# Attention masks added to the position bias on GpSimd instead of multiplied into the scores on TensorE

## The chip, the cores and the metric

The kernel runs on one core of one Trainium2 chip. The metric is the device time of one launch in microseconds (us). Five engines work side by side and meet through semaphores: TensorE (PE; its weight loads are PEld), VectorE (DVE), ScalarE (ACT), GpSimd (POOL) and SyncE (SP), which here issues the DMAs.

## The reference, cut to what matters

The program is four layers over `x` of shape (2, 1024, 256), each with a first part and an expert or product-key part. In layers 0 and 2 the first part is attention with 16 query heads of 64, one shared key and value head, a null key and a position bias per head. For batch b, head h, row i and columns j <= i:

```python
sim = q[b,h,i] . k[b,j] + bias[h,i,j]      # masked where mask[b,j] says so or j > i
p   = softmax([null_sim, sim])             # the null key comes first
out = p[0] * null_v + p[1:] @ v[b]
```

The bias depends on the head and not on the batch; the mask depends on the batch and not on the head.

## The kernel before

The kernel runs phase after phase with a barrier between them. The change is in `core_phase`, which runs twice, for layer 0 and layer 2, and which computes the three lines above from stored q, k and v.

Rows go in 8 tiles of 128. A unit is one head of one row tile of one batch; its width W is 128 times the row tile's number plus one, since later columns are not wanted. A quad is four units (four heads of one tile). `units` writes the order out: for each pair index p (0 to 3) and each group g of four heads come 16 units: a long quad (tile 7 - p, `s = 0`) and a short quad (tile p, `s = 1`) of batch 0, then the same of batch 1. The widths of a long and a short quad's tile always add up to 9 x 128. One core phase has 64 quads, 256 units. Each engine walks the same list, and each of its stages may lag some units behind.

What each engine does for a unit:

- SP loads the bias of a unit into `bias[s][h]` (L633 waits until VectorE has used the slot). A slot serves both batches, so 8 loads go out for 16 units.
- GpSimd stages queries once a quad: it copies the null scores (`nsn`, L646), and for each half hp rounds the queries (L652, `hi`) and subtracts (L655, `lo`), so that `khi` and `klo` products give float32 accuracy. Each `lo` waits for its `hi` (L654). `nsn` waits for VectorE's `diff` of two quads earlier.
- TensorE (`scores`) fills `ps_s`: it multiplies the identity by the key mask `km` (L675) and by the mask with the diagonal `dm` (L678, the last 128 columns), both bf16, which puts mask values into PSUM, then adds the `khi` and `klo` products (L681). Units wider than 512 are split in the middle, one half per PSUM bank. Later it transposes the probabilities (L689, L694), multiplies by v (L714) and turns the output back (L724).
- VectorE (`negated`, L748) takes score plus bias, negates, and keeps the row minimum; for batch 0 it waits for the bias load. It also copies half of the transposes (L756), and per quad makes `diff` (L765), `tot` (L772), `rinv` (L774), `nvp` (L775), `ot` (L782) and the output `qo` (L785).
- ScalarE takes exponentials (L812), the other transposes (L804), `oT` (L799) and `p0` (L820).

Semaphores are counted by `Steps`: `after(name, t)` is the count at which step `name` of round `t` is done. Some waits need a `sem_inc` between, named `waited` in the lists.

Of the kernel before, what the change touches and what calls it, by code (L numbers as in the profile page):

```python
# [19 lines left out]
F32 = mybir.dt.float32  # L20
# [5 lines left out]
ALU = mybir.AluOpType  # L26
# [3 lines left out]
P = 128  # L30
B, S, D = 2, 1024, 256
T = B * S
NT = T // P
TB = S // P
KD = D // P
H, DH = 16, 64
# [6 lines left out]
BANK = 512  # L43
# [469 lines left out]
def core_phase(nc, pool, c, att, bias_src, bias_made=None):  # L513
# [9 lines left out]
    G = NP // 2  # L523
    LONG, SHORT = TB, TB // 2
    PAIRS = TB // 2
    with Phase(nc, pool) as ph:
        stage = ph.sb("stage", [P, 2, 2, 2, P], F32R)
        bias = (ph.sb("bias_l", [P, 4, LONG * P]), ph.sb("bias_s", [P, 4, SHORT * P]))
# [3 lines left out]
        nsn = ph.sb("nsn", [P, 2, 4])  # L532
# [11 lines left out]

        bias_in = [[ph.sem() for _ in range(4)] for _ in range(2)]
        sp_b = ph.sem()
        gp_s = ph.steps("null hi0 waited0 lo0 hi1 waited1 lo1")
        pe_s = ph.steps("scores", 8)
        dve_s = ph.steps("waited neg", 8)
        act_s = ph.steps("exp", 8)  # L550
# [50 lines left out]
                    if w < lag:  # L601
                        fn(Slot(PAIRS - 1, G - 1, w - lag + 16))

        def halves(x):

            return [(0, x.W)] if x.W <= BANK else [(0, x.W // 2), (x.W // 2, x.W)]

        def scored(x):

            u = x.h % 2  # L610
            if x.W <= BANK:
                return ps_s[:, u, 0:x.W]
            return ps_s[:, u, :].rearrange("p (a n) -> p a n", a=2)[:, :, 0:x.W // 2]

        def spans(x, buf):
            v = buf[x.s][:, x.h, 0:x.W]
            return v if x.W <= BANK else v.rearrange("p (a n) -> p a n", a=2)

        def place(h):
            return slice((h % 2 * 2 + h // 2) * P, (h % 2 * 2 + h // 2 + 1) * P)  # L620

        @block.sync
        def _(sp):
            if bias_made is not None:
                sp.wait_ge(bias_made, 16)
            for p in range(PAIRS):
                with sp.Fori(0, G) as g:
                    for s in range(2):
                        for h in range(4):
                            x = Slot(p, g, s * 4 + h)  # L630

                            sp.wait_ge(dve_s.sem, dve_s.after("neg", x.n - 8))
                            sp.sem_inc(sp_b, 1)  # L633
                            sp.dma_start(bias[s][:, h, 0:x.W], bias_src(g * 4 + h, x.qt)).then_inc(bias_in[s][h], 16)

        @block.gpsimd
        def _(gp):
            gp_s.open(gp)

            def queries(x):  # L640
                if x.h:
                    return
                s, quad, tile = x.s, x.quad, x.b * TB + x.qt

                gp.wait_ge(dve_d.sem, dve_d.after("diff", quad - 2))
                gp.tensor_copy(nsn[:, s], att["nsn"][:, tile, bass.ds(x.g * 4, 4)]).then_inc(gp_s.sem, 1)  # L646

                gp.wait_ge(pe_s.sem, pe_s.after("scores", quad * 4 + 3 - 8))
                for hp in range(2):
                    own, other = slice(hp * DH, (hp + 1) * DH), slice((1 - hp) * DH, (2 - hp) * DH)  # L650
                    q_t = att["qo"][own, tile, bass.ds(x.g * 2, 2), :]
                    gp.tensor_copy(stage[own, s, hp], q_t).then_inc(gp_s.sem, 1)  # L652
                    gp.wait_ge(gp_s.sem, gp_s.after(f"hi{hp}", quad))
                    gp.sem_inc(gp_s.sem, 1)  # L654
                    gp.tensor_tensor(stage[other, s, hp], q_t, stage[own, s, hp].bitcast(F32),  # L655
                                     ALU.subtract).then_inc(gp_s.sem, 1)
                    gp.wait_ge(gp_s.sem, gp_s.after(f"lo{hp}", quad))

            units(gp, (0, queries))

        @block.tensor
        def _(pe):
            for s in (pe_s, pe_t, pe_u, pe_v, pe_o):
                s.open(pe)

            def scores(x):
                u, W, b = x.h % 2, x.W, x.b
                if x.h == 0:
                    pe.wait_ge(gp_s.sem, gp_s.after("lo1", x.quad))
                pe.wait_ge(dve_s.sem, dve_s.after("neg", x.n - 2))  # L670
                for j, (lo, hi) in enumerate(halves(x)):
                    at = j * BANK
                    diagonal = P if hi == W else 0
                    if hi - lo > diagonal:
                        pe.matmul(ps_s[:, u, at:at + hi - lo - diagonal], c["ident16"][:], att["km"][:, b, lo:hi - diagonal],  # L675
                                  start=True, stop=False, skip_group_check=True)
                    if diagonal:
                        pe.matmul(ps_s[:, u, at + hi - lo - P:at + hi - lo], c["ident16"][:], att["dm"][:, b * S + W - P:b * S + W],  # L678
                                  start=hi - lo == P, stop=False, skip_group_check=True)
                    for part in ("khi", "klo"):  # L680
                        ins = pe.matmul(ps_s[:, u, at:at + hi - lo], stage[:, x.s, x.h % 2, x.h // 2, :],  # L681
                                        att[part][:, b * S + lo:b * S + hi], start=False, stop=part == "klo", skip_group_check=True)
                ins.then_inc(pe_s.sem, 1)

            def transposes(x):
                pe.wait_ge(act_s.sem, act_s.after("exp", x.n))
                pe.wait_ge(act_t.sem, act_t.after("first", x.n - 1))
                for k in range(min(4, x.qt + 1)):
                    ins = pe.transpose(ps_pt[:, 0, k * P:(k + 1) * P], prob[x.s][:, x.h, k * P:(k + 1) * P], c["ident"][:])  # L689
                ins.then_inc(pe_t.sem, 1)  # L690
                if x.s == 0:
                    pe.wait_ge(dve_t.sem, dve_t.after("second", x.long - 1))
                    for k in range(4, x.qt + 1):
                        ins = pe.transpose(ps_pt[:, 1, (k - 4) * P:(k - 3) * P], prob[0][:, x.h, k * P:(k + 1) * P], c["ident"][:])  # L694
                    ins.then_inc(pe_u.sem, 1)

            def first_values(x):
                if x.h:
                    return

                pe.wait_ge(dve_o.sem, dve_o.after("ot", x.quad - 2))
                pe.wait_ge(act_t.sem, act_t.after("first", x.n + 3))
                values(x, 0, min(4, x.qt + 1))

            def second_values(x):
                if x.h or x.s:
                    return
                pe.wait_ge(dve_t.sem, dve_t.after("second", x.long + 3))
                values(x, 4, x.qt + 1)

            def values(x, first, end):
                for k in range(first, end):
                    for hp in range(2):
                        ins = pe.matmul(ps_o[hp * DH:(hp + 1) * DH, x.s, 0:2 * P], att["v"][:, x.b * TB + k, :],  # L714
                                        pT[x.s][:, k, hp * 2 * P:(hp + 1) * 2 * P], start=(k == 0), stop=(k == x.qt))
                if end == x.qt + 1:
                    ins.then_inc(pe_v.sem, 1)

            def turned_back(x):
                if x.h:  # L720
                    return
                pe.wait_ge(act_o.sem, act_o.after("oT", x.quad))
                for p in range(2):
                    ins = pe.transpose(ps_o[:, x.s, (2 + p) * P:(3 + p) * P], oT[:, x.s, p * P:(p + 1) * P], c["ident"][:])  # L724
                ins.then_inc(pe_o.sem, 1)

            units(pe, (0, scores), (9, first_values), (11, second_values), (12, turned_back), (4, transposes))

        @block.vector
        def _(dve):  # L730
# [3 lines left out]
            def negated(x):  # L734
                s, h = x.s, x.h
                if h == 0:
                    dve.wait_ge(gp_s.sem, gp_s.after("null", x.quad))

                if s == 0:
                    dve.wait_ge(pe_u.sem, pe_u.after("second", x.long - 4))  # L740
                else:
                    dve.wait_ge(pe_t.sem, pe_t.after("first", x.n - 8))
                if x.b == 0:
                    dve.wait_ge(bias_in[s][h], (x.pair + 1) * 16)
                dve.wait_ge(dve_s.sem, dve_s.after("neg", x.n - 1))
                dve.wait_ge(pe_s.sem, pe_s.after("scores", x.n))
                dve.sem_inc(dve_s.sem, 1)  # L747
                dve.tensor_tensor_reduce(out=spans(x, prob), in0=scored(x), in1=spans(x, bias), scale=-1.0,  # L748
                                         scalar=nsn[:, s, h:h + 1], op0=ALU.add, op1=ALU.min,
                                         accum_out=nmax[:, s, h:h + 1]).then_inc(dve_s.sem, 1)  # L750

            def second_blocks(x):
# [1723 lines left out]
```

## Time and profile before

| | us |
|---|---|
| median of 3 runs (lowest, highest) | 3416.87 (3411.93, 3421.95) |
| profiled execution, its own time | 3417.07 |
| profiled execution, span of its records | 3415.3 |
| core phase of layer 0, first staging to last output | 537.6 |
| core phase of layer 2, first staging to last output | 541.5 |
| TensorE busy in these two | 528.2 and 530.3 |
| GpSimd busy in these two | 158.3 and 156.7 |

The rows below come from one profiled execution. Busy time is the union of an engine's instruction records; records of TensorE overlap, so the sum over its groups is more than its busy time. "Idle before" is the time for which the engine stood still before instructions of the group, with what ended it.

### The profile page before, as it was taken

The page shows a single profiled execution, that of the slowest core. Times are in us where ns is not written, and L with a number is a line of the kernel's source. Part 1 is how long each engine was busy: PE and PEld are TensorE (multiplying, and loading weights), DVE is VectorE, ACT ScalarE, POOL GpSimd, SP SyncE. Part 2 cuts the span into 40 slices and gives each one's busy share as a digit, 9 for nine tenths or more (in the row PEclk, how much of TensorE's full clock was granted, in tenths as well). Part 3 has the DMA queues.
Part 4 walks back from the last instruction along what each step waited for, and adds up shares of the span by engine and source line. Part 5 has one row for each costly group of instructions (what it writes and reads, how often), then busy time and mean ns, then how long its engine had stood idle before and what let it go on. Part 6 is the DMA issues. An engine that isn't in the chain of part 4 may idle for free. (4 is left out here: it accounts for less than half of the span.)

```text
span 3415.3 us, 59080 instructions
## 1 busy us (share of the span) xinstructions
PE 2576.9 (75%) x16218; PEld 2002.9 (59%) x16219; DVE 1609.9 (47%) x4408; ACT 1409.2 (41%) x3317; POOL 778.5 (23%) x1016
## 2 busy tenths in 40 slices
PE   5799999983972732694469999998599998262596
PEld 2467777673972631463236677777577777152585
DVE  3477766541122233122676776664588882124011
ACT  2466667631220421231336666674345442132121
POOL 0122323212013033003122232331333320304101
PEclk9999999995986965897789999999899999595798
DMA  3122221103831835212002222220200000471785
GB/s 104 36 76 74 65 84 64 48 15 115 323 69 50 268 101 229 93 57 70 26 9 75 84 64 76 77 62 14 71 1 1 0 1 10 133 234 50 271 317 178
DMA packets 146045, 315.58 MB, mean 92 GB/s; under 512 B 22006, under 2 KB 97142, under 8 KB 139488
## 3 DMA queue, kind: packets, MB, share of 16 engines
q1 hardware_dynamic: 133600, 281.91, 24.6%
q0 software_dynamic: 12288, 31.83, 3.3%
q8 instruction: 67, 1.10, 0.1%
q14 instruction: 90, 0.74, 0.1%
HBM read 270.25 MB, written 53.55 MB: 95 GB/s over the span
## 5 line engine op out<-in xcount | busy, mean ns | idle before, releaser
L748 DVE CUSTOM_DVE_ANT_0 prob_l<-ps_s,bias_l,nsn 128x1024 f32<-128x1024 f32 (+3 forms) x256 | 277.1, 1082 | 184.0 <-DVEq L747 181.9
L681 PE MATMUL ps_s<-khi,stage 128*128 128x512 f32 (+5 forms) x768 | 342.1, 445 | 0.0
L948 POOL DMA_INDIRECT yg<-slot_outputs,slot x128 | 129.4, 1011 | 873.1 <-PEq L87 470.8
L812 ACT ACTIVATE prob_l<-prob_l,nmax 128x1024 f32<-128x1024 f32 (+3 forms) x256 | 252.2, 985 | 66.3 <-DVE nmax L748 63.2
L681 PE MATMUL ps_s<-klo,stage 128*128 128x512 f32 (+5 forms) x768 | 264.1, 344 | 0.0
L675 PE MATMUL ps_s<-km,ident 128*128 128x384 bf16 (+5 forms) x704 | 217.3, 309 | 10.5 <-POOL stage L655 10.0
L714 PE MATMUL ps_o<-pT_l,v 128*64 128x256 f32 x1664 | 207.8, 387 | 0.0
L646 POOL COPY nsn<-nsn 128x4 f32 (+1 forms) x128 | 24.3, 190 | 782.3 <-DVE diff L765 649.2
L1490 ACT ACTIVATE hT<-ps_h,ws 128x128 f32<-128x128 f32 x320 | 91.4, 369 | 262.9 <-PE ps_h L1463 262.9
L655 POOL TENSOR_TENSOR stage<-qo,stage 64x256 fp32r<-64x256 f32 x256 | 188.5, 737 | 47.3 <-POOLq L654 47.3
L804 ACT ACTIVATE pT_l<-ps_pt 128x512 f32<-128x512 f32 x256 | 152.9, 597 | 99.4 <-PE ps_pt L689 96.2
L272 PE MATMUL ps_q<-wf,xnT 128*128 128x512 f32 (+1 forms) x384 | 143.9, 527 | 49.8 <-ACT xnT L308 49.8
L748 DVE CUSTOM_DVE_ANT_0 prob_s<-ps_s,bias_s,nsn 128x128 f32<-128x128 f32 (+3 forms) x256 | 140.6, 549 | 74.2 <-DVEq L747 70.6
L804 ACT ACTIVATE cur_sb<-ps_pt 128x128 f32<-128x128 f32 (+3 forms) x256 | 112.1, 438 | 151.1 <-PE ps_pt L689 148.9
L2064 POOL TENSOR_TENSOR ss<-simx,sim 128x4096 f32<-128x4096 f32 x16 | 113.4, 7085 | 240.6 <-DVE simx L2212 240.6
L689 PE MATMUL ps_pt<-ident_sb,prob_l 128*128 128x128 f32 x1024 | 162.7, 282 | 5.2 <-ACT pT_l L804 2.8
L1574 PE MATMUL ps_x<-ident_sb,xs 128*128 128x128 f32 x160 | 35.7, 306 | 166.4 <-DMA ws<-in_L_cond_experts_dram 166.4
L681 PEld LDWEIGHTS ps_s<-khi,stage 128*128 128x128 f32 x768 | 147.5, 192 | 15.8 <-issue 0.7
L756 DVE COPY pT_l<-ps_pt 128x512 f32<-128x512 f32 (+3 forms) x256 | 125.2, 489 | 64.5 <-PE ps_pt L694 62.4
L1463 PEld LDWEIGHTS ps_h<-xT,ws 128*128 128x128 f32 x1280 | 153.6, 197 | 2.0
L1463 PE MATMUL ps_h<-xT,ws 128*128 128x128 f32 x1280 | 153.7, 280 | 0.0
L714 PEld LDWEIGHTS ps_o<-pT_l,v 128*64 128x64 f32 x1664 | 108.1, 136 | 76.1 <-issue 32.5
(323 smaller groups left out, 6046.0 us busy)
## 6 DMA issues: line engine op xcount, KB each, us to landing
ws<-in_L_ffn_experts_dram SPq DMA_DIRECT2D x40, 2052.0 KB, 7.5
ws<-in_L_cond_experts_dram SPq DMA_DIRECT2D x80, 384.0 KB, 4.4
xs<-slot_rows SPq DMA_DIRECT2D x160, 128.0 KB, 3.5
slot_outputs<-ys SPq DMA_DIRECT2D x160, 128.0 KB, 3.8
bias_l<-in_fside_16xSxS_dram SPq DMA_DIRECT2D x16, 512.0 KB, 3.9
mlp_w<-in_L_ffn_experts_dram SPq DMA_DIRECT2D x8, 1024.0 KB
bias_by_partition<-bias_table SPq DMA_DIRECT2D x1, 8192.0 KB, 32.8
bias_l<-bias_by_partition SPq DMA_DIRECT2D x16, 512.0 KB, 4.1
```

The costliest lines, as they stand in the source:

```text
L272: ins = pe.matmul(ps_q[:, lo:hi], xnT[:, u % 2, k, :], wf[:, k, lo:hi], start=(k == 0), stop=(k == KD - 1))
L655: gp.tensor_tensor(stage[other, s, hp], q_t, stage[own, s, hp].bitcast(F32), ALU.subtract).then_inc(gp_s.sem, 1)
L675: pe.matmul(ps_s[:, u, at:at + hi - lo - diagonal], c["ident16"][:], att["km"][:, b, lo:hi - diagonal], start=True, stop=False, skip_group ...
L681: ins = pe.matmul(ps_s[:, u, at:at + hi - lo], stage[:, x.s, x.h % 2, x.h // 2, :], att[part][:, b * S + lo:b * S + hi], start=False, stop ...
L689: ins = pe.transpose(ps_pt[:, 0, k * P:(k + 1) * P], prob[x.s][:, x.h, k * P:(k + 1) * P], c["ident"][:])
L714: ins = pe.matmul(ps_o[hp * DH:(hp + 1) * DH, x.s, 0:2 * P], att["v"][:, x.b * TB + k, :], pT[x.s][:, k, hp * 2 * P:(hp + 1) * 2 * P], sta ...
L748: dve.tensor_tensor_reduce(out=spans(x, prob), in0=scored(x), in1=spans(x, bias), scale=-1.0, scalar=nsn[:, s, h:h + 1], op0=ALU.add, op1= ...
L756: dve.tensor_copy(pT[0][:, 4:x.qt + 1, place(x.h)], ps_pt[:, 1, 0:n * P].rearrange("p (k n) -> p k n", n=P)).then_inc(dve_t.sem, 1)
L804: act.activation(pT[x.s][:, 0:n, place(x.h)], ps_pt[:, 0, 0:n * P].rearrange("p (k n) -> p k n", n=P), ACT.Copy).then_inc(act_t.sem, 1)
L812: act.activation(prob[x.s][:, x.h, 0:x.W], prob[x.s][:, x.h, 0:x.W], ACT.Exp, bias=nmax[:, x.s, x.h:x.h + 1], scale=-1.0, accum_out=rsum[: ...
L948: gp.indirect_dma_start(out=yg[:, k, t, :], out_offset=None, in_=self.ys_dram[0:self.n_slots, :], in_offset=bass.IndirectOffsetOnAxis(ap=s ...
L1463: ins = pe.matmul(o, ws[:, u, k * F + f * P:k * F + (f + 1) * P], xT[:, u % 2, k * P:(k + 1) * P], start=(k == 0), stop=(k == KD - 1))
```

## The change

GpSimd adds the masks to the bias in SBUF, and TensorE no longer multiplies them. Since the masks differ by batch, the bias is loaded once per batch, 16 loads for 16 units. The additions lie in GpSimd's list two units behind the staging (`(2, masks), (0, queries)`), two instructions per unit: the columns before the diagonal block with `km` (for the first row tile, 64 columns of `dm`), then the rest with `dm`. Staging is spread over the four units of a quad: `hi0`, then `nsn` and `lo0`, then `hi1`, then `lo1`. Each waits for the addition before it, and each addition for the staging step before it. TensorE starts its accumulation with `khi`, and splits at 512 columns instead of the middle. VectorE waits for the unit's second addition instead of the load.

```diff
-        gp_s = ph.steps("null hi0 waited0 lo0 hi1 waited1 lo1")
+        gp_s = ph.steps("hi0 waited0 null waited lo0 hi1 waited1 lo1")
+        gp_m = ph.steps("free mask diagonal", 8)
...
-                    for s in range(2):
-                        for h in range(4):
-                            x = Slot(p, g, s * 4 + h)
-
-                            sp.wait_ge(dve_s.sem, dve_s.after("neg", x.n - 8))
-                            sp.sem_inc(sp_b, 1)
-                            sp.dma_start(bias[s][:, h, 0:x.W], bias_src(g * 4 + h, x.qt)).then_inc(bias_in[s][h], 16)
+                    for w in range(16):
+                        x = Slot(p, g, w)
+
+                        sp.wait_ge(dve_s.sem, dve_s.after("neg", x.n - 8))
+                        sp.sem_inc(sp_b, 1)
+                        sp.dma_start(bias[x.s][:, x.h, 0:x.W], bias_src(g * 4 + x.h, x.qt)).then_inc(bias_in[x.s][x.h], 16)
...
+            def masks(x):
+
+
+                gp.wait_ge(bias_in[x.s][x.h], (x.pair * 2 + x.b + 1) * 16)
+                if x.h < 3 or not isinstance(x.quad, int) or x.quad < TB * G * 2 - 1:
+                    gp.wait_ge(gp_s.sem, gp_s.after(("lo0", "hi1", "lo1", "hi0")[x.h], x.quad + (x.h == 3)))
+                else:
+                    gp.wait_ge(gp_m.sem, gp_m.after("diagonal", x.n - 1))
+                gp.sem_inc(gp_m.sem, 1)
+                first = x.W - P if x.qt else DH
+                own = att["km"][:, x.b, 0:first] if x.qt else att["dm"][:, x.b * S:x.b * S + first]
+                to = bias[x.s][:, x.h, :]
+                gp.tensor_tensor(to[:, 0:first], to[:, 0:first], own, ALU.add).then_inc(gp_m.sem, 1)
+                gp.tensor_tensor(to[:, first:x.W], to[:, first:x.W], att["dm"][:, x.b * S + first:x.b * S + x.W],
+                                 ALU.add).then_inc(gp_m.sem, 1)
+
             def queries(x):
...
+                s, quad, tile, hp = x.s, x.quad, x.b * TB + x.qt, x.h // 2
+                own, other = slice(hp * DH, (hp + 1) * DH), slice((1 - hp) * DH, (2 - hp) * DH)
+                q_t = att["qo"][own, tile, bass.ds(x.g * 2, 2), :]
+                if x.h == 0:
+
+                    gp.wait_ge(pe_s.sem, pe_s.after("scores", quad * 4 + 3 - 8))
+                gp.wait_ge(gp_m.sem, gp_m.after("diagonal", x.n - 2))
+                if x.h % 2 == 0:
+                    gp.tensor_copy(stage[own, s, hp], q_t).then_inc(gp_s.sem, 1)
                     return
...
+                gp.wait_ge(gp_s.sem, gp_s.after(f"hi{hp}", quad))
+                gp.sem_inc(gp_s.sem, 1)
+                if hp == 0:
+
+                    gp.wait_ge(dve_d.sem, dve_d.after("diff", quad - 2))
+                    gp.tensor_copy(nsn[:, s], att["nsn"][:, tile, bass.ds(x.g * 4, 4)]).then_inc(gp_s.sem, 1)
+                    gp.wait_ge(gp_s.sem, gp_s.after("null", quad))
                     gp.sem_inc(gp_s.sem, 1)
...
+                gp.tensor_tensor(stage[other, s, hp], q_t, stage[own, s, hp].bitcast(F32),
+                                 ALU.subtract).then_inc(gp_s.sem, 1)
+
+            units(gp, (2, masks), (0, queries))
...
-                for j, (lo, hi) in enumerate(halves(x)):
-                    at = j * BANK
-                    diagonal = P if hi == W else 0
-                    if hi - lo > diagonal:
-                        pe.matmul(ps_s[:, u, at:at + hi - lo - diagonal], c["ident16"][:], att["km"][:, b, lo:hi - diagonal],
-                                  start=True, stop=False, skip_group_check=True)
-                    if diagonal:
-                        pe.matmul(ps_s[:, u, at + hi - lo - P:at + hi - lo], c["ident16"][:], att["dm"][:, b * S + W - P:b * S + W],
-                                  start=hi - lo == P, stop=False, skip_group_check=True)
+                for lo in range(0, W, BANK):
+                    hi = min(lo + BANK, W)
                     for part in ("khi", "klo"):
-                        ins = pe.matmul(ps_s[:, u, at:at + hi - lo], stage[:, x.s, x.h % 2, x.h // 2, :],
-                                        att[part][:, b * S + lo:b * S + hi], start=False, stop=part == "klo", skip_group_check=True)
+                        ins = pe.matmul(ps_s[:, u, lo:hi], stage[:, x.s, x.h % 2, x.h // 2, :], att[part][:, b * S + lo:b * S + hi],
+                                        start=part == "khi", stop=part == "klo")
...
-                if x.b == 0:
-                    dve.wait_ge(bias_in[s][h], (x.pair + 1) * 16)
+                dve.wait_ge(gp_m.sem, gp_m.after("diagonal", x.n))
...
-                dve.tensor_tensor_reduce(out=spans(x, prob), in0=scored(x), in1=spans(x, bias), scale=-1.0,
-                                         scalar=nsn[:, s, h:h + 1], op0=ALU.add, op1=ALU.min,
+                dve.tensor_tensor_reduce(out=prob[s][:, h, 0:x.W], in0=ps_s[:, h % 2, 0:x.W], in1=bias[s][:, h, 0:x.W],
+                                         scale=-1.0, scalar=nsn[:, s, h:h + 1], op0=ALU.add, op1=ALU.min,
```

## Rows read from the trace of the kernel before

**Rows 1.** The page: busy time by engine, and two lines of 40 slices.
```profile
PE 2576.9 (75%) x16218; PEld 2002.9 (59%) x16219; DVE 1609.9 (47%) x4408; ACT 1409.2 (41%) x3317; POOL 778.5 (23%) x1016
...
PE   5799999983972732694469999998599998262596
...
PEclk9999999995986965897789999999899999595798
```

**Rows 2.** Stretches: the two core phases; busy us per engine, granted clock, DMA share.
```profile
144.70:682.30 537.60, 528.16 (x3808) 376.62 (x3808) 360.02 (x1024) 356.89 (x897) 158.25 (x320) 0.99 0.22 71
1787.00:2328.50 541.50, 530.34 (x3808) 378.31 (x3808) 361.52 (x1026) 358.04 (x898) 156.73 (x320) 0.99 0.22 71
```

**Rows 3.** Waits, first core phase: who for whom, us in total, times, longest.
```profile
POOL nsn L646 <- DVE diff L765: 322.6, 62, 8.3
```

**Rows 4.** Groups by shape, TensorE, first core phase: two widths of the mask multiplication.
```profile
L675 PE MATMUL ps_s<-km,ident 128*128 128x512 bf16 x32 | 12.7, 396 | 5.3 <-POOL stage L655 5.0 <-DVE nmax L748 0.2
...
L675 PE MATMUL ps_s<-km,ident 128*128 128x128 bf16 x32 | 7.0, 219 | 0.0
```

**Rows 5.** GpSimd by line, whole span: durations min/median/max; L860 mean ns.
```profile
L655 POOL TENSOR_TENSOR stage<-qo,stage x256: 718/729/1011, 145.5 to 2305.8; 64x256 fp32r<-64x256 f32 x128
...
L652 POOL CAST stage<-qo x256: 388/396/678, 144.9 to 2305.2; 64x256 fp32r x96, 64x256 fp32r<-64x256 f32 x32
...
L646 POOL COPY nsn<-nsn x128: 186/188/408, 144.7 to 2303.5; 128x4 f32 x96, 128x4 f32<-128x4 f32 x32
...
L449 POOL TENSOR_TENSOR qn<-raw,rn x16: 1901/1903/1990, 1667.6 to 1781.4; 128x1024 f32<-128x1024 f32 x16
...
L2064 POOL TENSOR_TENSOR ss<-simx,sim x16: 7055/7058/7176, 2427.1 to 2774.2; 128x4096 f32<-128x4096 f32 x16
...
L860 POOL COPY o<-qo 128x1024 f32 x32 | 33.2, 1042 | 140.3 <-PE ps_t L876 93.7 <-PEq L54 46.6
```

**Rows 6.** Timeline of GpSimd, one quad's staging: start us, us, instruction, idle before.
```profile
175.34 0.39 POOL L652 CAST stage<-qo 64x256 fp32r x1
175.91 0.73 POOL L655 TENSOR_TENSOR stage<-qo,stage 64x256 fp32r<-64x256 f32 x1 [0.18 <-POOLq L654]
176.82 0.40 POOL L652 CAST stage<-qo 64x256 fp32r x1 [0.18 <-POOL stage L655]
```

**Rows 7.** VectorE's L765, L775, L785 over the span; timeline where it meets GpSimd.
```profile
L765 DVE TENSOR_TENSOR diff<-nmax,nsn x128: 152/157/165, 158.4 to 2317.7; 128x4 f32<-128x4 f32 x128
...
L775 DVE TENSOR_TENSOR nvp<-nv,p x128: 393/395/397, 163.1 to 2322.1; 128x256 f32<-128x256 f32 x128
...
L785 DVE TENSOR_TENSOR qo<-ot,rinv x128: 424/572/977, 176.5 to 2328.0; 128x256 f32 x96, 128x256 f32<-128x256 f32 x32
...
183.62 0.39 POOL L652 CAST stage<-qo 64x256 fp32r x1
183.67 0.62 DVE L785 TENSOR_TENSOR qo<-ot,rinv 128x256 f32 x1 [0.15 <-DVE ot L782]
184.19 0.73 POOL L655 TENSOR_TENSOR stage<-qo,stage 64x256 fp32r<-64x256 f32 x1 [0.18 <-POOLq L654]
...
184.22 1.28 DVE L748 CUSTOM_DVE_ANT_0 prob_l<-ps_s,bias_l,nsn 128x1024 f32<-128x1024 f32 x1
...
193.38 0.42 DVE L785 TENSOR_TENSOR qo<-ot,rinv 128x256 f32 x1
193.44 0.62 POOL L652 CAST stage<-qo 64x256 fp32r x1 [0.17 <-POOL stage L655]
```

**Rows 8.** DMA issues, first core phase (KB, us to landing), and SP's waits.
```profile
bias_l<-in_fside_16xSxS_dram SPq DMA_DIRECT2D x13, 512.0 KB, 3.8
...
SPq L633 <- DVE nmax L748: 405.0, 120, 18.8
```

**Rows 9.** Timeline, first core phase: the last L748 and the last instruction.
```profile
670.72 0.75 DVE L748 CUSTOM_DVE_ANT_0 prob_s<-ps_s,bias_s,nsn 128x512 f32<-128x512 f32 x1
...
681.86 0.43 DVE L785 TENSOR_TENSOR qo<-ot,rinv 128x256 f32<-128x256 f32 x1
```

More of the change, by code:

```diff
@@ L602, in units @@
                         fn(Slot(PAIRS - 1, G - 1, w - lag + 16))
[L604 to L617, printed above, removed]
         def place(h):
@@ L638, in _ @@
             gp_s.open(gp)
-            def queries(x):
-                if x.h:
-                    return
[L643 to L653, printed above, removed]
+            gp_m.open(gp)
@@ L654, in queries @@
                     gp.sem_inc(gp_s.sem, 1)
[L655 to L659, printed above, removed]
+                gp.tensor_tensor(stage[other, s, hp], q_t, stage[own, s, hp].bitcast(F32),
+                                 ALU.subtract).then_inc(gp_s.sem, 1)
+            units(gp, (2, masks), (0, queries))
```

## The prediction

> **What bounds the kernel now.** I read the page's busy shares first [rows 1]: TensorE is busy 75% of the span, but the change touches two stages only, the core phases of layers 0 and 2, so what counts is who is full there. The stretch view gives both [rows 2]: 537.6 and 541.5 us, TensorE busy 528 and 530 of them at a granted clock of 0.99, VectorE 360, ScalarE 357, GpSimd 158 and 157. In them TensorE is the bound and GpSimd has two thirds of the time to spare. The view of waits says the same from GpSimd's side [rows 3]: of its time in the first phase 322.6 us are waits of `nsn` for VectorE's `diff`: GpSimd is ahead of the others and stands until they catch up. A phase is 64 quads (four heads of one row tile), 256 units (one head). The order is fixed: per pair index a long quad and a short quad of each batch, so a long and a short quad together always have 4 x 9 x 128 = 4608 bias columns. 537.6 / 32 = 16.8 us is the price of such a couple now; the question is what each engine needs per couple afterwards.
>
> **TensorE, removed.** Per couple 19 multiplications by the identity (L675 11, L678 8) go. Their recorded times overlap, so I price by slope: 396 ns for 512 columns against 219 for 128 is 0.46 ns a column [rows 4], times 4608 is 2.1 us. TensorE would then need 16.8 - 2.1 = 14.7 us a couple, 470 us a phase. The loads of the identity lie beside multiplications and give at most a little more. The new split at 512 columns instead of the middle keeps the number of score multiplications and their columns: nothing. If TensorE stayed the bound, this alone would be worth 2 x 68 = 136 us.
>
> **GpSimd, added.** Each unit gets two additions, 16 in a couple, 4608 columns together, 288 each on average. No mask addition is in the trace, but L655, a subtraction of two float32 streams from SBUF, 256 columns, is nearly of that size: 729 ns [rows 5]. The tiny copy L646 gives what an instruction costs with almost no columns, 188 ns; so L655 is 188 + 256 x 2.11. With that, the masks cost 16 x 0.188 + 4608 x 2.11 ns = 3.0 + 9.7 = 12.7 us a couple. The low end comes from the other two-stream rows, both with a broadcast operand: (1903 - 188) / 1024 = 1.68 and (7058 - 188) / 4096 = 1.68 ns a column [rows 5]. That gives 3.0 + 7.7 = 10.7 us. Taking all of L655's surplus as fixed cost instead (299 + 1.68 a column) gives 12.5, the same as 12.7: the row is so near in size that the split hardly matters. I take 12.7, because L655 too has no broadcast operand. That the mask is bf16 has no row with two streams; I leave it at nothing.
>
> The Trainium skill, GPSIMD Engine Reference, section 3.1, gives about 2.6 cycles an element at 1.2 GHz for a two-input addition, and its section 4.1 says to keep elementwise work off GpSimd, as VectorE is about twice as fast. By its 4497 ns for 2048 columns the same 188 ns leave an estimate of 2.10 ns a column, so the sum by the page is the sum by L655; it speaks against the cheaper broadcast rows, and against the change.
>
> **GpSimd, kept.** Staging stays: per quad two L655, two L652 and one L646, per couple 4 x 0.729 + 4 x 0.396 + 2 x 0.188 = 4.9 us [rows 5].
>
> **GpSimd, new waits.** Masks and staging steps alternate, and each waits for the last one's completion. The timeline shows what such a wait costs: between the end of L652 and the start of L655, and between L655 and the next L652, 0.18 us inside the loop [rows 6]. A quad has 4 waits in front of masks, 4 in front of staging steps and 1 between `nsn` and `lo0`: 18 in a couple, 3.2 us. A unit's two additions stand back to back without a wait. Register arithmetic for the waits may add some; no row prices it.
>
> So GpSimd needs 12.7 + 4.9 + 3.2 = 20.8 us a couple, against 16.8 that the couple takes now and 14.7 that TensorE would want. 32 couples are 667 us. GpSimd becomes the bound.
>
> **VectorE and the shared way into SBUF.** The additions don't only take time, they collide. L775 and L785 are both VectorE instructions on two SBUF tensors of 256 columns. L775 comes when GpSimd rests: 393 to 397 ns in all 128 cases. L785 comes when GpSimd stages: 424 to 977 [rows 7]. In the timeline L785 takes 0.62 us with a cast running, and a cast that begins inside an L785 takes 0.62 instead of 0.39. L748, with only one of its two inputs in SBUF, does not show it: 1.28 us beside L655. Each quad has four VectorE instructions with two SBUF inputs: L765 and L772 on four columns (0.16 each), L775 (0.40), L785 (0.42), 1.14 us [rows 7]. For GpSimd the cost is between nothing (they fall into its 0.18 us pauses) and all of it, 2.3 us a couple or 73 us a phase; I take half, 35. For VectorE a wait lasts at most one addition (896 columns: 0.188 + 1.89 = 2.1 us); with instructions of 0.3 to 2.1 us the mean wait at a random moment is about 0.5 (for the couple with 1024 and 128 columns half the sum of its squared durations over its time, 21.7 / 2 / 20.8), eight times a couple 4 us on top of 360 / 32 = 11.3. That is 15.3, under 20.8: VectorE follows.
>
> **The bias, loaded per batch.** The loads double. The largest took 3.8 us to land, and SP waited 405 us in the first phase for `neg` [rows 8]. A slot comes free after `neg` of eight units earlier and is wanted eight units, 20 us, later; DMA share goes from 0.22 to under 0.4. Nothing, hidden by that distance. The waits on SP hold back only further bias loads.
>
> **Ends of the stage.** GpSimd starts the stage as now; behind the last mask stands what stands behind the last L748 now, from 670.72 to 682.29, 11.6 us [rows 9].
>
> **Sum.** 667 + 35 + 12 = 714 us a phase, two are 1428, against 537.6 + 541.5 = 1079: +349. The profiled execution took 3417.07 us around its span of 3415.3, 0.2 above the median shown, so 3417 + 349 = 3766.
>
> **Rivals.**
> (A) *Cheaper additions*: 1.68 ns a column. Per couple 18.8 us, 604 a phase; with nothing for collisions 2 x 616, +153, 3570; with half of them +223, 3640. For it: two rows; against it: both have a broadcast operand, and L655 has none. 13%.
> (B) *Dearer collisions and a ring*: GpSimd loses all 73 us: 2 x 752, +425, 3842. If VectorE is late by then, `nsn` waits for `diff` of two quads back. That can happen with the largest long quads, between two short quads: 8 couples a phase with some 3 us each, 48 us in all, 3890. For it: the largest values of L655 (1011) and L652 (678) [rows 5]. 20%. The Trainium skill, SBUF — State Buffer, section "SBUF: two separate sides", calls the way that VectorE and GpSimd share an exclusive lock held for a whole instruction, taken by VectorE instructions with two SBUF inputs. The stretched L785 and casts agree; how often an addition loses its turn no row shows.
> (C) *TensorE slows*: with pauses its granted clock might fall from 2.4 to 1.2 GHz for stretches. At half clock throughout, 14.7 a couple would be 29, more than 20.8. Against it: the page's slices where TensorE is busy 6 or 7 tenths show a clock of 8 or 9 tenths [rows 1]. 2%, 3900 or more.
> (D) *The other side: faster.* If an addition ran at the rate of one stream, (1042 - 188) / 1024 = 0.83 ns a column (L860) [rows 5], the masks cost 6.8 a couple, GpSimd 15.0 and a phase 479 + 12 = 491: -97, 3320. It decides at 538 = 32 x (3.0 + 4.9 + 3.2 + 4.608 r) + 12, r = 1.15 ns a column, two thirds of the cheapest two-stream row. 4%; 1% lies so near to that point that nothing can be told.
>
> **Chances and range.** Forecast 60% (its own range 3690 to 3830), A 13, B 20, C 2, D 4, no change 1. Slower by over 0.3%, about what a measurement of this kernel can tell, is forecast, A, B and C: 95%. The range runs from 3610 (A with most collisions) to 3880 (B almost whole); it leaves out A's cheap half, the end of B, C and D, under 2 in 10.
>
> **What would show it.** In the profile after: both phases near 714 us; GpSimd busy over 80% of them, TensorE under 75%, with waits of VectorE's L748 group on GpSimd's additions where now nearly none are on GpSimd. The additions: 896 columns about 2.1 us, 128 about 0.46. L785 and L775 longer than 0.42 and 0.40 in most cases. Staging gaps of 0.18. The forecast is wrong if the large addition takes under 1.2 us, if GpSimd shows long waits for `diff` or `scores` (then a ring sets the pace, not its work), or if TensorE is still full.

## The result, and the profile after

The changed kernel takes 3667.1 us (median of 8, 3655.7 to 3670.3) against 3418.6 (median of 8 runs of the kernel before): 1.0724 times as long, interval 1.0708 to 1.0740. The forecast was 3766, in a range of 3610 to 3880; its own narrower range (3690 to 3830) was missed. The direction and the mechanism held, the size was 99 us too large.

Line numbers differ a little from kernel to kernel. In the changed one the additions are L639 and L640, staging is L652 (`hi`), L659 (`nsn`) and L662 (`lo`), scores are L680, `negated` is L746, `diff` L763, `nvp` L773 and `qo` L783.

The page of the changed kernel: span, busy time by engine, GpSimd and TensorE's clock in 40 slices.

```profile
span 3668.8 us, 60058 instructions
...
PE 2572.2 (70%) x15002; PEld 1993.4 (54%) x15003; DVE 1715.6 (47%) x4408; ACT 1408.7 (38%) x3317; POOL 1530.2 (42%) x2040
...
POOL 0388888851101324002228888887133330303101
...
PEclk9999888888798685798788998989989999695698
```

GpSimd has gone from 23% to 42% of the span, and in both core phases it is at 8 tenths in slice after slice. TensorE executes 1216 instructions less than in [rows 1] and is busy as long as before. The same stretches as [rows 2], in the same columns:

```profile
144.70:807.30 662.60, 523.52 (x3200) 370.04 (x3200) 415.31 (x1024) 356.34 (x897) 533.00 (x832) 0.89 0.36 115
1911.00:2578.30 667.30, 524.01 (x3214) 370.29 (x3212) 415.51 (x1035) 359.61 (x900) 533.76 (x833) 0.89 0.36 114
```

The phases have grown by 125.0 and 125.8 us, together nearly the whole difference. GpSimd's busy time has more than tripled, VectorE's has grown by 55 us although it executes the same 1024 instructions, and TensorE's clock is 0.89 where it was 0.99. The view of waits of the first phase, where [rows 3] had GpSimd waiting 322.6 us for `diff`:

```profile
PE ps_s L680 <- POOL stage L662: 113.7, 46, 12.4
...
DVE prob_l L746 <- POOL bias_l L640: 51.6, 10, 14.2
...
POOL nsn L659 <- DVE diff L763: 1.4, 3, 0.5
```

The wait has turned round: TensorE waits for staged queries and VectorE for masked bias, up to 12 and 14 us at a time, and GpSimd waits for hardly anybody. What it does, by line and shape in the first phase (busy us, mean ns, idle before):

```profile
L662 POOL TENSOR_TENSOR stage<-qo,stage 64x256 fp32r<-64x256 f32 x128 | 93.6, 731 | 25.4 <-POOLq L655 13.4 <-POOLq L661 12.0
L639 POOL TENSOR_TENSOR bias_l<-bias_l,km 128x896 f32<-128x896 f32 x32 | 60.8, 1899 | 8.3 <-POOL stage L652 2.9 <-DMA bias_l<-in_fside_16xSxS_dram 2.5 <-POOL stage L662 2.1
L640 POOL TENSOR_TENSOR bias_l<-bias_l,dm 128x128 f32<-128x128 f32 x128 | 57.7, 451 | 0.0
L639 POOL TENSOR_TENSOR bias_l<-bias_l,km 128x768 f32<-128x768 f32 x32 | 53.2, 1662 | 6.0 <-POOL stage L652 2.5 <-POOL stage L662 2.1 <-issue 1.3
```

And in time, two units with 1024 columns, with the VectorE instruction that the second one meets (start us, us, instruction, idle before):

```profile
168.47 1.89 POOL L639 TENSOR_TENSOR bias_l<-bias_l,km 128x896 f32<-128x896 f32 x1 [0.17 <-issue]
170.32 0.43 POOL L640 TENSOR_TENSOR bias_l<-bias_l,dm 128x128 f32<-128x128 f32 x1
170.81 0.40 POOL L652 CAST stage<-qo 64x256 fp32r<-64x256 f32 x1
171.36 0.39 DVE L773 TENSOR_TENSOR nvp<-nv,p 128x256 f32<-128x256 f32 x1
171.38 2.11 POOL L639 TENSOR_TENSOR bias_l<-bias_l,km 128x896 f32<-128x896 f32 x1 [0.17 <-issue]
173.45 0.42 POOL L640 TENSOR_TENSOR bias_l<-bias_l,dm 128x128 f32<-128x128 f32 x1
174.07 0.72 POOL L662 TENSOR_TENSOR stage<-qo,stage 64x256 fp32r<-64x256 f32 x1 [0.20 <-POOLq L655]
```

An undisturbed addition of 896 columns takes 1.89 us, not the 2.1 forecast; it is 188 ns + 1.90 ns a column. One here takes 2.11, one of the few that met a VectorE instruction, `nvp` at 171.36. The second addition of a unit starts just before the first one's record ends, and a pause of 0.17 to 0.20 us stands at a change between masks and staging (0.06 in front of the cast at 170.81).

### The profile page after: what moved, and what is told of

Same layout as the page of the kernel before. It is cut to its first block and busy times, and to the rows that moved or that the text cites. A ratio compares the mean times of both kernels' runs of the same rounds, so it can differ in the third digit from the quotient of the medians.

```text
span 3668.8 us, 60058 instructions
## 1 busy us (share of the span) xinstructions
PE 2572.2 (70%) x15002; PEld 1993.4 (54%) x15003; DVE 1715.6 (47%) x4408; ACT 1408.7 (38%) x3317; POOL 1530.2 (42%) x2040
## 5 line engine op out<-in xcount | busy, mean ns | idle before, releaser
L680 PE MATMUL ps_s<-khi,stage 128*128 128x512 f32 (+3 forms) x768 | 343.2, 447 | 242.1 <-POOL stage L662 234.7
L746 DVE CUSTOM_DVE_ANT_0 prob_l<-ps_s,bias_l,nsn 128x1024 f32<-128x1024 f32 (+3 forms) x256 | 276.8, 1081 | 341.5 <-DVEq L745 223.6
L639 POOL TENSOR_TENSOR bias_l<-bias_l,km 128x896 f32<-128x896 f32 (+3 forms) x256 | 393.0, 1535 | 50.6 <-POOL stage L652 20.4
L680 PEld LDWEIGHTS ps_s<-khi,stage 128*128 128x128 f32 x768 | 169.3, 220 | 287.6 <-issue 168.3
L680 PE MATMUL ps_s<-klo,stage 128*128 128x512 f32 (+3 forms) x768 | 292.8, 392 | 0.0
L713 PE MATMUL ps_o<-pT_l,v 128*64 128x256 f32 x1664 | 234.0, 424 | 0.0
L662 POOL TENSOR_TENSOR stage<-qo,stage 64x256 fp32r<-64x256 f32 x256 | 187.8, 734 | 51.2 <-POOLq L655 27.3
L680 PEld LDWEIGHTS ps_s<-klo,stage 128*128 128x128 f32 x768 | 170.7, 222 | 15.7
L652 POOL CAST stage<-qo 64x256 fp32r (+1 forms) x256 | 103.3, 403 | 171.8 <-PEq L54 133.0
L746 DVE CUSTOM_DVE_ANT_0 prob_s<-ps_s,bias_s,nsn 128x128 f32<-128x128 f32 (+3 forms) x256 | 140.2, 547 | 71.6 <-DVEq L745 57.8
L713 PEld LDWEIGHTS ps_o<-pT_l,v 128*64 128x64 f32 x1664 | 120.3, 154 | 87.3 <-issue 45.5
L688 PEld LDWEIGHTS ps_pt<-ident_sb,prob_l 128*128 128x128 f32 x1024 | 111.7, 143 | 81.1 <-issue 74.8
```

Source lines behind the costliest of these rows:

```text
L639: gp.tensor_tensor(to[:, 0:first], to[:, 0:first], own, ALU.add).then_inc(gp_m.sem, 1)
L680: ins = pe.matmul(ps_s[:, u, lo:hi], stage[:, x.s, x.h % 2, x.h // 2, :], att[part][:, b * S + lo:b * S + hi], start=part == "khi", stop=p ...
L746: dve.tensor_tensor_reduce(out=prob[s][:, h, 0:x.W], in0=ps_s[:, h % 2, 0:x.W], in1=bias[s][:, h, 0:x.W], scale=-1.0, scalar=nsn[:, s, h:h ...
```

## The experiments

All were compared with runs of the kernel before on the same chip. A difference from the changed kernel, below, is one of medians taken on different chips; worked out from the ratios instead it comes out up to 8 us higher or lower. "Phase" is the first core phase in the run's profile, first staging to last output: 537.6 us before, 662.5 after (144.76 to 807.23).

**Is TensorE still on the path?** One part undone: TensorE multiplies the masks again, GpSimd adds them too.

```diff
+                    if inner > lo:
+                        pe.matmul(ps_s[:, u, lo:inner], c["ident16"][:], att["km"][:, b, lo:inner],
+                                  start=True, stop=False, skip_group_check=True)
+                    if hi == W:
+                        pe.matmul(ps_s[:, u, W - P:W], c["ident16"][:], att["dm"][:, b * S + W - P:b * S + W],
+                                  start=inner <= lo, stop=False, skip_group_check=True)
...
```

> The changed kernel, but TensorE multiplies the masks as well, as before (a masked score gets the mask value twice). Theory (GpSimd's work sets the pace of both core phases, TensorE follows with time to spare): 3667 us within 0.4%, each phase near 662 us, the granted clock of TensorE higher than 0.89. Rival 1 (TensorE, slowed by its lower clock and by waits, is still on the path): the 68 us a phase that its multiplications cost at full clock come back, 3735 to 3800 us.

Measured: 3682.6 us, ratio 1.0785 (1.0767 to 1.0803), 15 us over the changed kernel; the phase 669.5. Its stretch, without the last 3 us of the phase:

```profile
145.00:812.00 667.00, 566.94 (x3764) 391.94 (x3766) 408.05 (x1022) 357.93 (x896) 535.84 (x832) 0.93 0.35 114
```

TensorE does 564 instructions more in this stretch and is busy 43 us longer at a higher clock, and the phase grows by 7 us. So what the change takes from TensorE is worth next to nothing once GpSimd is the bound. The 15 us in all are a little over the expected 0.4%; GpSimd's waits for `diff` grew from 1.4 to 7.5 us in this phase, which is most of its 7.

**Do GpSimd's columns set the pace?** The first addition of each unit is cut to 64 columns, so this kernel leaves out most of the key mask.

```diff
-                gp.tensor_tensor(to[:, 0:first], to[:, 0:first], own, ALU.add).then_inc(gp_m.sem, 1)
+                gp.tensor_tensor(to[:, 0:DH], to[:, 0:DH], own[:, 0:DH], ALU.add).then_inc(gp_m.sem, 1)
```

> The changed kernel, but the first addition of each unit covers 64 columns only (most of the key mask is left out). GpSimd then needs per couple 5.0 staging + 3.4 waits + 16 short additions 5.9 = 14.3 us, TensorE 14.7 at full clock. Theory (GpSimd's columns set the pace): both phases fall from 662 to 475 to 510 us, 3290 to 3360 us in all, below the kernel before; TensorE is full again at a clock near 1. Rival (a ring of waits between GpSimd, TensorE and VectorE sets the pace, the columns do not): a fall of under 60 us, above 3600 us.

Measured: 3325.5 us, ratio 0.9743 (0.9722 to 0.9764); the phase 492.7. The middle of it:

```profile
200.00:600.00 400.00, 386.76 (x2708) 277.59 (x2707) 323.18 (x870) 300.48 (x758) 298.30 (x705) 1.00 0.52 160
```

With the columns gone the phase falls by 170 us, below the one before by 45, and TensorE is 97% busy at clock 1.00. All waits and all instructions of the change are still there, so the rival, a ring of waits, falls. TensorE's busy time in the phase is 463.7 us against 528.2 before: 64.5 us less, close to the 68 that the slope gave. The phase gained only 45 of them, since TensorE's idle time grew from 9 to 29 us: its waits for ScalarE's copies of the transposes went from 1.4 to 12.6 us, and its first wait for staged queries from 5.0 to 10.1.

**Why 1.90 ns a column, and not 2.11?** The key mask is kept as float32 (the diagonal mask stays bf16).

```diff
-        ... "km": sb("km", [P, B, S], BF16),
+        ... "km": sb("km", [P, B, S]),
```

> The changed kernel with the key mask kept as float32 instead of bf16, so that the long additions read two float32 streams. In the changed kernel an addition takes 188 ns + 1.90 ns a column, not the 2.11 of the prediction. Theory (the second stream is read faster as bf16): 896 columns take 2.08 us instead of 1.89, some 3600 columns a couple x 0.21 ns x 64 couples = +48 us, 3715 us. Rival (1.90 is the rate of any two streams on 128 partitions, and L655 is dearer for another reason): no change within 0.4%, 3667 us.

Measured: 3718.4 us, ratio 1.0895 (1.0876 to 1.0913), 51 over the changed kernel; 48 expected. GpSimd by shape, first phase:

```profile
L639 POOL TENSOR_TENSOR bias_l<-bias_l,km 128x896 f32<-128x896 f32 x32 | 67.5, 2108 | 8.2 <-POOL stage L652 2.9 <-DMA bias_l<-in_fside_16xSxS_dram 2.4 <-POOL stage L662 2.1
L639 POOL TENSOR_TENSOR bias_l<-bias_l,km 128x768 f32<-128x768 f32 x32 | 58.4, 1826 | 6.0 <-POOL stage L652 2.5 <-POOL stage L662 2.1 <-issue 1.3
```

768 columns take 164 ns more, 0.21 a column: two float32 streams cost 2.11, as L655 said. A bf16 second stream is cheaper, 1.90.

**What do the pauses cost?** Staging of a quad in one piece: `hi0`, `hi1`, `lo0`, `lo1`, then four units of masks, with four waits of GpSimd for itself where there were nine. No work is left out.

```diff
-        gp_s = ph.steps("hi0 waited0 null waited lo0 hi1 waited1 lo1")
-        gp_m = ph.steps("free mask diagonal", 8)
+        gp_s = ph.steps("hi0 hi1 waited0 lo0 waited1 lo1 null")
+        gp_m = ph.steps("mask diagonal", 8)
...
+                if x.h == 3 and (not isinstance(x.quad, int) or x.quad < TB * G * 2 - 1):
+                    gp.wait_ge(gp_s.sem, gp_s.after("lo1", x.quad + 1))
...
+                for hp in range(2):
+                    gp.tensor_copy(stage[half[hp], s, hp], q_t[hp]).then_inc(gp_s.sem, 1)
+                for hp in range(2):
+                    gp.wait_ge(gp_s.sem, gp_s.after(("hi1", "lo0")[hp], quad))
                     gp.sem_inc(gp_s.sem, 1)
+                    gp.tensor_tensor(stage[half[1 - hp], s, hp], q_t[hp], stage[half[hp], s, hp].bitcast(F32),
+                                     ALU.subtract).then_inc(gp_s.sem, 1)
```

> The changed kernel, but the staging of a quad stands in one piece ahead of its masks, so that GpSimd waits for its own instructions 4 times a quad and not 9 times; no work is left out. Theory (each such wait costs GpSimd 0.18 to 0.2 us and GpSimd sets the pace): 5 x 0.19 x 64 = 60 us a phase less, 3547 us. Rival (the pauses are hidden, GpSimd has slack in them): 3667 us within 0.4%.

Measured: 3512.6 us, ratio 1.0295 (1.0277 to 1.0312), 155 less than the changed kernel; the phase 587.3, 75 less, where 60 were expected. GpSimd's timeline shows the masks of one unit, the copy of `nsn` and the masks of the next unit without a pause between them:

```profile
212.43 1.90 POOL L634 TENSOR_TENSOR bias_l<-bias_l,km 128x896 f32<-128x896 f32 x1
214.29 0.43 POOL L635 TENSOR_TENSOR bias_l<-bias_l,dm 128x128 f32<-128x128 f32 x1
214.66 0.39 POOL L644 COPY nsn<-nsn 128x4 f32 x1
215.01 0.30 POOL L634 TENSOR_TENSOR bias_s<-bias_s,dm 128x64 f32<-128x64 f32 x1
```

Where a wait is gone, not only its 0.19 us go: the next instruction starts 0.04 to 0.06 us before the last one's end. From the first staging to the last mask, GpSimd's idle time fell from 112 to 46 us; its busy time fell by 5 us, as more records overlap, and the end behind the last mask by 4. That makes up the 75. No version without any of these waits was timed: the subtraction writes the other half of the partitions than it reads, and in every kernel here the instruction after it waits for it. The Trainium skill, GPSIMD Engine Reference, section 2.1, states that consecutive instructions are no barrier between GpSimd's cores. No run here shows what happens without the waits.

**What does a collision cost GpSimd?** Three more VectorE instructions per quad with two SBUF inputs; and as control three that sum a row, with one.

```diff
...
+                for i in range(3):
+                    dve.tensor_tensor(extra[:, i], att["nv"][:].unsqueeze(1).to_broadcast([P, 4, DH]),
+                                      att["nk"][:].unsqueeze(1).to_broadcast([P, 4, DH]), ALU.mult)
```

> The changed kernel with three more VectorE instructions per quad that read two SBUF tensors of 256 columns (into a scratch tile, nothing else uses it). Theory (VectorE waits for the running addition to end, GpSimd's next instruction loses about 0.2 us, not VectorE's whole 0.4): 192 more a phase x up to 0.2 us, +20 to +80 us, 3690 to 3745; the added instructions last over 0.6 us on average, against 0.39 alone. Rival 1 (GpSimd loses VectorE's whole instruction each time, 3 x 0.4 x 64 = 77 us a phase): +150 or more, 3815 and above. Rival 2 (GpSimd loses nothing): under +15.

```diff
...
+                for i in range(3):
+                    dve.tensor_reduce(extra[:, i], att["nv"][:].unsqueeze(1).to_broadcast([P, 4, DH]), AX, ALU.add)
```

> Control for the run before: three more VectorE instructions per quad of the same 256 columns with one SBUF input (a sum over a row). VectorE gets about the same work, but nothing on two SBUF tensors. Theory (only instructions on two SBUF inputs meet GpSimd): 3667 us within 0.4%, the added ones near 0.4 us each. Rival (any VectorE work on SBUF, or VectorE's own load, costs GpSimd time): as much as in the run before.

Measured: 3730.7 us (1.0896, 1.0874 to 1.0918), 64 over the changed kernel; the control 3674.6 (1.0726, 1.0699 to 1.0753), not to be told from it. The added instructions over both phases, min/median/max, first with two inputs, then the control:

```profile
L777 DVE TENSOR_TENSOR extra<-nv,nk x384: 409/643/2101, 171.5 to 2640.2; 128x256 f32<-128x256 f32 x192
```

```profile
L777 DVE TENSOR_REDUCE extra<-nv x384: 401/405/415, 171.4 to 2577.1; 128x4 f32<-128x256 f32 x192
```

With two inputs an instruction of 0.4 us lasts up to 2.1, with one it never varies. The timeline of the first of these runs shows who pays:

```profile
192.59 2.17 POOL L640 TENSOR_TENSOR bias_l<-bias_l,km 128x896 f32<-128x896 f32 x1 [0.18 <-POOL stage L653]
192.62 0.39 DVE L774 TENSOR_TENSOR nvp<-nv,p 128x256 f32<-128x256 f32 x1
192.94 3.00 DVE L777 TENSOR_TENSOR extra<-nv,nk 128x256 f32<-128x256 f32 x3
194.72 0.60 POOL L641 TENSOR_TENSOR bias_l<-bias_l,dm 128x128 f32<-128x128 f32 x1
195.53 0.99 POOL L663 TENSOR_TENSOR stage<-qo,stage 64x256 fp32r<-64x256 f32 x1 [0.21 <-POOLq L656]
```

And its view of waits, first phase:

```profile
POOL nsn L660 <- DVE diff L764: 16.3, 16, 2.7
```

VectorE's three take 3.0 us instead of 1.2, beside GpSimd's instructions. These lose 0.17 to 0.28 us, not 0.4, and the 0.28 of the long addition fall where it met `nvp`, not an added instruction. In this phase GpSimd is busy 22 us longer than in the changed kernel (555.1 against 533.0), 0.11 us for each of the 192 added instructions. And 16 us of the phase are GpSimd waiting for `diff`, since VectorE is now late: the ring of rival B, small. The Trainium skill, SBUF — State Buffer, section "SBUF: two separate sides", speaks of an exclusive lock that the loser waits out. For VectorE the trace agrees (2.1 us at worst, a whole addition); for GpSimd it agrees only in part, as the rows above show a loss of 0.17 to 0.28 us where it met instructions of 0.4.

**The loads alone.** The kernel before with the bias loaded per batch and nothing else:

```diff
-                    for s in range(2):
-                        for h in range(4):
-                            x = Slot(p, g, s * 4 + h)
+                    for w in range(16):
+                        x = Slot(p, g, w)
...
```

> The kernel before with one part of the change alone: the bias is loaded once per batch, 16 loads for 16 units. Theory (the loads are hidden by the distance of eight units): 3417 us within 0.3%. Rival (the loads are late at the large widths, or collide): over 3430 us, with waits of VectorE for the bias.

Measured: 3420.8 us, ratio 1.0000 (0.9988 to 1.0011). The doubled loads cost nothing, as forecast.

**A version that beats both.** Staging in one piece, and TensorE keeps the key mask of some heads of the long quads (here three, `x.h >= 1`); GpSimd does the rest.

```diff
...
+                inner = W - P if (x.s == 0 and x.h >= 1) else 0
...
+                    if inner > lo:
+                        pe.matmul(ps_s[:, u, lo:min(hi, inner)], c["ident16"][:], att["km"][:, b, lo:min(hi, inner)],
+                                  start=True, stop=False, skip_group_check=True)
...
+                if x.s == 0 and x.h >= 1:
+                    for lo in (x.W - P, x.W - DH):
+                        gp.tensor_tensor(to[:, lo:lo + DH], to[:, lo:lo + DH], att["dm"][:, x.b * S + lo:x.b * S + lo + DH],
+                                         ALU.add).then_inc(gp_m.sem, 1)
+                    return
```

> Work shared out: staging in one piece, and in long quads TensorE multiplies the key mask for three of the four heads, GpSimd keeps the diagonal blocks, the fourth head and the short quads; no work is left out. GpSimd: 17.95 us a couple as measured with staging in one piece, less 2112 columns x 1.9 ns, plus 3 x 0.19, is 14.5. TensorE: 16.8 now less 0.46 ns for 2496 columns is 15.65. Theory (the fuller of the two sets the pace): TensorE, 501 to 515 us a phase, 3340 to 3375 us in all, faster than the kernel before by 1 to 2%. Rival (each mask that GpSimd holds delays VectorE, whoever is fuller): 3410 us or more.

> As the run that shares the work out, but TensorE keeps the key mask of two heads of a long quad, GpSimd takes the other two. GpSimd: 17.95 us a couple with staging in one piece, less 1408 columns x 1.9 ns, plus 2 x 0.19, is 15.65; TensorE, 96% busy with three heads at 16.3 us a couple, gets 704 columns less, 16.0. Theory (TensorE still sets the pace, just): 3365 to 3388 us. Rival (the two are so level that GpSimd's waits for scores and for diff add up): 3390 to 3420 us.

> As the run with two heads, but TensorE keeps the key mask of one head of a long quad only. GpSimd: 17.95 - 704 columns x 1.9 ns + 0.19 = 16.8 us a couple; TensorE about 15.7. Theory (GpSimd sets the pace again, at 1.9 ns a column): 16.8 x 32 + 17 = 555 us a phase, 3440 to 3460 us, slower than the kernel before. Rival (GpSimd's pauses leave slack): near 3390 us.

| heads of a long quad whose key mask TensorE keeps | us | ratio to before (interval) | phase |
|---|---|---|---|
| 3 | 3388.2 | 0.9897 (0.9880 to 0.9914) | 522.8 |
| 2 | 3374.0 | 0.9875 (0.9854 to 0.9897) | 517.9 |
| 1 | 3434.6 | 1.0047 (1.0033 to 1.0061) | 544.8 |
| 0 (staging in one piece alone) | 3512.6 | 1.0295 (1.0277 to 1.0312) | 587.3 |

The same stretch, 200 to 600 us, with two heads and with one:

```profile
200.00:600.00 400.00, 384.50 (x2663) 270.49 (x2662) 326.48 (x823) 283.38 (x718) 351.19 (x663) 1.00 0.48 152
```

```profile
200.00:600.00 400.00, 366.25 (x2474) 252.76 (x2474) 328.10 (x781) 265.69 (x679) 366.37 (x629) 1.00 0.45 143
```

With two heads TensorE is 96% busy, with one 92%, and GpSimd 88% and 92% with its pauses on top: the bound changes sides between them. Three heads came out over the expected 3340 to 3375, at 3388: TensorE is busy 15.4 us a couple, but the phase takes 16.3, with waits of TensorE for ScalarE's and VectorE's copies of the transposes (11.2 and 6.1 us a phase). One head came out under its 3440 to 3460, at 3435. The best of the four, a gain of 1.25%, lies where the two sums of its expectation are nearly level (15.65 and 16.0 us a couple). It is a small gain, since all of TensorE's masks took only 64.5 us of its time in a phase.

## Why the prediction was right, and where its size was off

- *GpSimd becomes the bound.* Right, and shown from both sides: work given back to TensorE costs 15 us of 136, GpSimd's columns taken away give 342. *TensorE's price*, 68 us a phase, was right as busy time (64.5), but the stage would have gained only 45 of them.
- *The additions*, 406 us a phase by L655's 2.11 ns a column. Measured 384 in records, of which 188 + 1.90 a column make 376. The step "That the mask is bf16 has no row with two streams; I leave it at nothing" was worth -30 us a phase, and the float32 mask put 51 us back over two phases. Rival A's 1.68 did not come; the truth lies between its rows and L655.
- *Collisions*, half of 73, 35 a phase, for GpSimd. Additions and staging together lost about 12 (384 - 376, and 160 measured for staging against 156). This is the second mis-sized term, -23. The bounds, 0 and 73, were right; half was too much. VectorE's wait, forecast at 4 us a couple, was 55 / 32 = 1.7.
- *Pauses*, 104 a phase: GpSimd's idle time from its first staging to its last mask is 112, 4 of them a bias load and `diff`. *Staging*, 156: 160, its share of the collisions in it.
- *Ends*: GpSimd's last addition ends at 789.89 and the phase at 807.23, 17 us instead of 12, since VectorE is some 6 us behind by then. Back-to-back additions overlap by 0.04 us each, 11 us a phase that the sum did not have.
- Together 714 - 30 - 23 + 8 + 5 - 11 = 663, and 662.5 was measured.
- *Rivals*. B's ring is not there (1.4 us of waits for `diff`). C's clock fell, to 0.89 and not to half, and TensorE was not the bound. D's single-stream rate did not come.

The time is nearer to rival A's 3640 (with half of the collisions) than to the forecast's 3766. That is in part luck: A's rate, 1.68, was not measured, and too low a rate and too dear collisions cancel in it.

Of the signs named in advance: GpSimd is busy 80%, at the edge of what was said; TensorE 79% and not under 75, as its clock fell (the same 3200 instructions are busy 523.5 us at 0.89 here and 463.7 at 0.99 with the short first additions); the large addition 1.9 us, not 2.1. Of VectorE's two-input instructions `diff` and `nvp` lengthened in most cases, compared with [rows 7]; `qo` has a longer maximum, but its median fell from 572 to 454 ns (min/median/max, whole span):

```profile
L763 DVE TENSOR_TENSOR diff<-nmax,nsn x128: 150/298/1852, 166.1 to 2567.5; 128x4 f32<-128x4 f32 x128
...
L773 DVE TENSOR_TENSOR nvp<-nv,p x128: 393/517/1777, 171.4 to 2571.9; 128x256 f32<-128x256 f32 x128
...
L783 DVE TENSOR_TENSOR qo<-ot,rinv x128: 424/454/2066, 187.3 to 2577.8; 128x256 f32 x96, 128x256 f32<-128x256 f32 x32
```

The cause of the 0.04 us overlap, and why GpSimd loses only part of VectorE's instruction, stay open: the records show no more.

## What to carry to other kernels

An engine's idle share says how much work it can take, but price the work in that engine's own rows of the nearest size first: 4608 columns that cost TensorE 2.0 us of busy time (64.5 us over 32 couples) cost GpSimd 11.8. Count the pauses as well as the instructions, since nine waits of an engine for itself per quad, some 108 us a phase, cost more here than TensorE's masks ever did. When work moves between engines, share it out until both are full: moving all of it lost 7%, moving the right part gained 1.25%.

## What was not expected of the hardware

- GpSimd adds a bf16 stream to a float32 one at 1.90 ns a column, two float32 streams at 2.11, and streams with a broadcast operand at 1.68 [rows 5].
- TensorE's granted clock fell to 0.89 of its 2.4 GHz level when it had to wait for GpSimd up to 12 us at a time, though it stayed busy 79% of the phase; with staging in one piece it was 0.97 at 84% (490.50 of 587.00 us), with the masks multiplied twice 0.93 at 85% and waits of up to 12 us again, and 97% busy with the short first additions it was 1.00. It cost next to nothing here, since TensorE was not the bound.
